# A mixture's slot-by-token one-hots: transposed on TensorE, or compared from a row of token numbers

## The chip, the cores and the metric

One core of a Trainium2 chip runs the whole program in one launch. The metric is the device time of that launch in microseconds (us), as the median of several runs; a run of the kernel before and runs of the changed kernel are made on the same chip. All numbers below are in us unless marked otherwise.

## What is computed

Two transformer layers on x of shape (4, 256, 128), 1024 tokens of 128 features: attention to a context, a mixture of experts, attention again, a second mixture. The change lies in the first mixture:

```python
def _L0_ffn_ref(x, gate_w, gate_b, w1, w2, w3, ws1, ws2, ws3):
    E, K, CAP = 64, 6, 64
    xf = x.reshape(-1, D); T = xf.shape[0]                    # 1024 tokens
    scores = softmax(xf @ gate_w.T, axis=-1)
    _, idx = top_k(scores + gate_b, K)
    weights = take_along_axis(scores, idx, axis=1)
    flat_e = idx.reshape(-1); order = argsort(flat_e); se = flat_e[order]
    counts = bincount(flat_e, length=E); starts = cumsum(counts) - counts
    pos = arange(T * K) - starts[se]; tok = order // K
    xb = zeros((E, CAP, D)).at[se, pos].set(xf[tok], mode='drop')
    h = silu(einsum('ecd,eid->eci', xb, w1)) * einsum('ecd,eid->eci', xb, w3)
    yb = einsum('eci,edi->ecd', h, w2)
    valid = pos < CAP
    contrib = yb[se, minimum(pos, CAP - 1)]
    y = zeros_like(xf).at[tok].add(contrib * (weights.reshape(-1)[order] * valid)[:, None])
    z = silu(xf @ ws1.T) * (xf @ ws3.T) @ ws2.T               # shared experts
    return y + z
```

Each of the 64 experts has 64 slots, each slot one token or none.

## The kernel before

Every engine has one instruction stream written out by hand, and the streams meet in semaphores: an instruction waits until a counter has reached a value, and an instruction that ends raises one. Nothing is reordered.

**Groups.** The 64 experts go in eight groups of eight (`NG`, `GE`): 512 slots per group, in four blocks of 128 slots (`NPAIR`, index j; the code's pairs of experts). For a group g the kernel does this:

- VectorE, `dispatch` (line 1654): the token-by-slot one-hots, 128 tokens by 512 slots for each of the 8 chunks of tokens, by comparing ranks with slot numbers, in two halves of chunks. They stand in a ring of four buffers (`onehots`, line 191; `RINGH`).
- TensorE, `slot_numbers` (line 1124): one-hots times `sparts` gives each slot its weight (in three parts) and its token's number (in two parts), into bank 2. VectorE, `slot_values` (1670), sums the parts into `wslot`, `token_f` and the integer `slot_token`.
- GpSimd (line 635): four indirect DMAs gather the tokens' rows from DRAM into `xg`. TensorE, `gathered_transposes` (1099), transposes them into bank 7; ScalarE, `gathered` (822), copies them into `xb`.
- TensorE, `hidden` (1136): 16 products with w1 and w3 into banks 5 and 6. ScalarE takes Silu (843), VectorE multiplies by the other half and the weight into `gv` (1710). TensorE, `hidden_transposes` (1158), puts gv transposed into bank 7, ScalarE copies it into `gT` (852), and `outputs` (1169) multiplies by w2 into bank 7.
- ScalarE copies the outputs as the high part `yh` (856), VectorE subtracts for the low part `yl` (1723). TensorE, `combine` (1107), adds the outputs back to the tokens in banks 0 and 1: 16 products of yh and yl with the slot-by-token one-hots `PTs` (128 slots by 1024 tokens per block).
- The `PTs` are the one-hots transposed: `dispatch_transposes(g, j)` (1149) makes eight transposes per block on TensorE into bank 3 (even j) or 4 (odd j), and VectorE (`dispatch_even`, 1683) or ScalarE (`dispatch_odd`, 830) casts them into `PTs`, one set of four.

**Order.** TensorE's loop over groups (1192 to 1209) runs hidden(g), one-hot transposes of block 0, slot_numbers(g + 2), combine(g - 1), gathered_transposes(g + 1), one-hot transposes of block 1, hidden_transposes(g), those of blocks 2 and 3, outputs(g). Bank 7 serves gathered rows, hidden rows and outputs in turn. In the helper `mm` (956) all products have the line 957. Ahead of the loop stand the first slot numbers, the rest of the shared experts (`shared_hidden`, `shared_outputs`) and group 0's gathered rows.

**SP's queue** loads the groups' weights into a ring of three (`group_weights`, 428; two DMAs of 704 KB and 352 KB). Group g from 3 on is requested when outputs(g - 3) are done (471); behind group 3's request stand three DMAs that fill buffers in DRAM for the second mixture with zeros (474 to 480). The second mixture's first weights follow (482), since they land where some of the one-hots stood.

**GpSimd** makes constants first (563 to 608), then parts of the first attention's keys (613) and the like; behind the last gather it fills buffers for the second attention (645 to 659).

## Time and profile before

| what | value |
| --- | --- |
| median of three runs | 342.66 us (342.39 to 343.57) |
| the profiled execution | 341.37 us |
| its span, first to last instruction | 339.5 us |
| busy: TensorE, VectorE, ScalarE, GpSimd | 278.0 (82%), 200.5 (59%), 145.5 (43%), 146.0 (43%) |
| mean granted clock of TensorE | 0.933 |
| the first mixture's groups, first to last output products | about 72 to 151 |

The profile is of one execution. PE is TensorE, PEld its weight loads, DVE VectorE, ACT ScalarE, POOL GpSimd, SP SyncE. Matmuls are pipelined, and a row that groups several runs from the first start to the last end, so the distance between the starts of two rows is the better measure of what a piece takes. "[idle before <-releaser]" is how long the engine did nothing before the row, and what ended that.

### The profile page before, as it was taken

The page shows a single profiled execution, that of the slowest core. Times are in us where ns is not written, and L with a number is a line of the kernel's source. Part 1 is how long each engine was busy: PE and PEld are TensorE (multiplying, and loading weights), DVE is VectorE, ACT ScalarE, POOL GpSimd, SP SyncE. Part 2 cuts the span into 40 slices and gives each one's busy share as a digit, 9 for nine tenths or more (in the row PEclk, how much of TensorE's full clock was granted, in tenths as well). Part 3 has the DMA queues.
Part 4 walks back from the last instruction along what each step waited for, and adds up shares of the span by engine and source line. Part 5 has one row for each costly group of instructions (what it writes and reads, how often), then busy time and mean ns, then how long its engine had stood idle before and what let it go on. Part 6 is the DMA issues. An engine that isn't in the chain of part 4 may idle for free.

```text
span 339.5 us, 5865 instructions
## 1 busy us (share of the span) xinstructions
PE 278.0 (82%) x2112; PEld 174.9 (52%) x2112; DVE 200.5 (59%) x543; ACT 145.5 (43%) x290; POOL 146.0 (43%) x178
## 2 busy tenths in 40 slices
PE   1996658778978888988488999996858899998993
PEld 0576325456767767866213445444315434677631
DVE  2666897465474563446597677773603461596466
ACT  1354230332253145442426667663525333676540
POOL 5873464554224318615453333333360262254630
PEclk9998975999999999999658999997897999999999
DMA  6972193549984554140636420103010002400043
GB/s 209 293 278 96 36 205 61 41 33 239 215 208 109 143 144 34 34 153 1 167 82 153 101 63 5 63 3 125 8 31 2 0 21 55 119 10 20 27 141 120
DMA packets 26105, 32.65 MB, mean 96 GB/s; under 512 B 3076, under 2 KB 18488, under 8 KB 25884
## 3 DMA queue, kind: packets, MB, share of 16 engines
q1 hardware_dynamic: 23147, 28.11, 29.9%
q0 software_dynamic: 2016, 3.22, 8.1%
q10 hardware_dynamic: 912, 0.95, 0.9%
q8 instruction: 17, 0.28, 0.3%
q14 instruction: 13, 0.10, 0.1%
HBM read 23.36 MB, written 9.59 MB: 97 GB/s over the span
## 4 chain that ended last, share of the span: by engine, by line
PE 58%; DVE 14%; ACT 8%; issue 8%; DMA 4%; POOL 3%; another core or an unknown queue 2%; ACTq 1%; DVEq 0%; SPq 0%; POOLq 0%
PE bank L957 49%; PE bank L1166 3%; DVE score L1903 2%; PE bank L1154 2%; DMA packc<-in_packc 2%; ACT pbuf L914 1%; PE bank L1311 1%; ACT ctxT L828 1%; POOL rstd L587 1%; DVE xn L1529 1%; DMA big<-q_parts 1%; DVE pbuf L1661 1%; DMA big<-ctxT 1%; PE bank L1104 1%
## 5 line engine op out<-in xcount | busy, mean ns | idle before, releaser
L640 POOL DMA_INDIRECT ew<-normalised,slot_token x32 | 32.3, 1010 | 48.8 <-DVE slot_token L1681 41.2
L1903 DVE TENSOR_REDUCE score<-bank 128x2 f32<-128x512 f32 x64 | 41.7, 687 | 15.7 <-PE bank L957 14.8
L914 ACT ACTIVATE pbuf<-bank 128x512 f32<-128x512 f32 x64 | 36.8, 600 | 22.2 <-PE bank L957 19.4
L942 ACT ACTIVATE pbuf<-bank,biases 128x512 f32<-128x512 f32 (+1 forms) x44 | 26.9, 614 | 23.8 <-PE bank L957 20.7
L1687 DVE CAST splits<-bank 128x1024 fp32r<-128x1024 bf16 x16 | 19.6, 1225 | 28.4 <-PE bank L957 21.5
L957 PE MATMUL bank<-splits,frbuf 128*128 128x512 f32 (+1 forms) x144 | 32.0, 373 | 0.8 <-ACT frbuf L856 0.8
L957 PE MATMUL bank<-ks,big 128*128 128x256 bf16 x128 | 28.5, 313 | 2.6 <-DVE score L1903 1.5
L957 PE MATMUL bank<-big,ks 128*128 128x256 bf16 x128 | 25.8, 285 | 2.2 <-ACT pbuf L914 1.8
L957 PEld LDWEIGHTS bank<-splits,frbuf 128*128 128x128 f32 x144 | 24.5, 188 | 5.1 <-ACT splits L834 1.0
L957 PE MATMUL bank<-pbuf,ew 128*128 128x512 f32 x48 | 26.0, 631 | 0.0
L957 PE MATMUL bank<-xnT,ew 128*128 128x512 f32 x48 | 25.0, 603 | 0.0
L828 ACT COPY ctxT<-bank 128x512 f32<-128x512 f32 x8 | 4.7, 586 | 40.7 <-PE bank L1104 34.5
L957 PE MATMUL bank<-pbuf,vaug 128*9 128x256 f32 x256 | 20.1, 389 | 1.3 <-issue 1.3
L957 PEld LDWEIGHTS bank<-ks,big 128*128 128x128 bf16 x128 | 9.2, 103 | 22.1 <-DVE score L1903 15.7
L587 POOL TENSOR_TENSOR rstd<-veps,mhalf 128x4 f32<-128x4 f32 (+1 forms) x10 | 9.0, 904 | 26.9 <-DVE veps L1521 23.4
L714 POOL DMA_INDIRECT dispatched<-xn,didx x16 | 15.8, 985 | 10.0 <-DVE xn L1820 5.8
L834 ACT CAST splits<-bank 128x1024 fp32r<-128x1024 bf16 x16 | 16.2, 1011 | 8.8 <-PE bank L1154 8.5
L957 PE MATMUL bank<-xnT,packa 128*88 128x512 f32 (+2 forms) x28 | 15.4, 675 | 1.5 <-ACT xnT L778 1.4
L683 POOL CAST nmp<-score 128x16 bf16<-128x16 f32 x8 | 1.6, 198 | 34.1 <-DVE score L1903 34.1
L957 PEld LDWEIGHTS bank<-big,ks 128*128 128x128 bf16 x128 | 10.7, 101 | 10.8 <-ACT pbuf L914 5.3
L726 POOL DMA_INDIRECT returned<-ctxT,big x12 | 11.7, 976 | 9.3 <-DVE ctxT L1882 5.9
L957 PE MATMUL bank<-frbuf,splits 128*128 128x320 f32 x60 | 14.0, 333 | 1.3 <-DVE frbuf L1950 1.3
(225 smaller groups left out, 577.3 us busy)
## 6 DMA issues: line engine op xcount, KB each, us to landing
big<-in_w SPq DMA_DIRECT2D x8, 704.0 KB
ew<-in_ew SPq DMA_DIRECT2D x16, 256.0 KB, 3.2
big<-in_w SPq DMA_DIRECT2D x8, 352.0 KB
ks<-k_parts SPq DMA_DIRECT2D x4, 512.0 KB, 8.5
k_parts<-parts SPq DMA_DIRECT2D x2, 768.0 KB, 5.1
q_parts<-parts SPq DMA_DIRECT2D x8, 192.0 KB, 2.4
big<-q_parts SPq DMA_DIRECT2D x3, 384.0 KB, 4.7
returned<-vbuf SPq DMA_DIRECT2D x1, 1024.0 KB
```

What stands on the lines that cost most here:

```text
L587: pool.tensor_tensor(out=rstd[:, cs], in0=veps[:, cs], in1=mhalf[:, 0:n], op=ALU.pow).then_inc(ln_rstd, 1)
L640: pool.indirect_dma_start(out=xg[:, g % 2, j, :], out_offset=None, in_=xn_dram, in_offset=bass.IndirectOffsetOnAxis(ap=slot_token[:, g % 3 ...
L714: pool.indirect_dma_start(out=disp_dram, in_=xn[:, c, :], in_offset=None, out_offset=bass.IndirectOffsetOnAxis(ap=didx[:, c, k:k + 1], axi ...
L726: pool.indirect_dma_start(out=yl_dram if last else y_dram, in_=yrow[0:n, j % 2, a, :], in_offset=None, out_offset=bass.IndirectOffsetOnAxi ...
L828: a.copy(xb[:, g % 2, :], bank[7][:, :]).then_inc(e_xb, 1)
L834: a.copy(PTs[:, j, :], bank[4][:, :].bitcast(BF16)).then_inc(e_PTa, 1)
L914: a.activation(prob1[:, e % NPROB, :], bank[2 + e % 2][:, :], ACT.Exp).then_inc(a_exp, 1)
L942: a.activation(act[:, n % 4, 0:w], bank[n % 3][:, 0:w], ACT.Gelu, bias=bias).then_inc(f_act, 1)
L957: return pe.matmul(out_, lhsT, rhs, start=start, stop=stop, skip_group_check=True)
L1166: ins = pe.transpose(bank[7][0:I0, chunk(j)], gv[:, j, :], ident[:, :])
L1687: v.tensor_copy(PTs[:, j, :], bank[3][:, :].bitcast(BF16)).then_inc(e_PTv, 1)
L1903: v.tensor_reduce(nm1[:, c, 2 * hp:2 * hp + 2], bank[m % 2][:, :].rearrange("p (h k) -> p h k", h=2), X, ALU.max, negate=True).then_inc(a_ ...
```

## The change

The slot-by-token one-hots are no longer transposed. A row of token numbers 0 to 1023 (`iota_t`) is made once on GpSimd and compared with each slot's token number (`token_f`, one per partition): VectorE does this for blocks 0 and 2 in one operation (is_equal), ScalarE for blocks 1 and 3 in two (the distance |token - number|, then max(0, 1 - distance)). `PTs` becomes two sets, `token_f` a ring of three, the one-hots a ring of three. Gathered rows are transposed into bank 3 and hidden rows into bank 4, which the one-hots' transposes leave free, and bank 7 holds outputs alone. On TensorE combine is split into its two banks, with the hidden rows' transposes between them; ahead of the loop, group 0's gathered rows and hidden products come before the shared outputs.

```diff
@@ -46,7 +46,8 @@
 LOWEST = -3.0e38
-RINGH = 4
+RINGH = 3
+EVEN, ODD = (0, 2), (1, 3)
...
@@ -189,8 +191,7 @@
         onehots = [pbuf[:, 0, :], pbuf[:, 1, :],
-                   ew[:, :, :, :].rearrange("p r i f -> p (r i f)")[:, 0:2048].bitcast(BF16),
-                    qkbuf[:, :, :].rearrange("p a t -> p (a t)").bitcast(BF16)]
+                   ew[:, :, :, :].rearrange("p r i f -> p (r i f)")[:, 0:2048].bitcast(BF16)]
...
@@ -228,10 +229,10 @@
         xb = ctxT[:, :].rearrange("p (a s) -> p a s", a=2)
-        PTs = splits[:, 0:4 * T].rearrange("p (j t) -> p j t", j=4)
+        PTs = splits[:, 0:2 * NPAIR * T].rearrange("p (r j t) -> p r j t", r=2, j=NPAIR)
         wslot = sb("wslot", [P, 3, NPAIR])
         slot_token = sb("slot_token", [P, 3, NPAIR], U32)
-        token_f = sb("token_f", [P, NPAIR])
+        token_f = sb("token_f", [P, 3, NPAIR])
...
@@ -479,7 +480,7 @@
                                  view(zrow, (0, T // P), (1, P))).then_inc(z_out, 16)
-            sp.wait_ge(e_T, NPAIR * (NG - 1))
+            sp.wait_ge(e_xgT, NG - 1)
...
@@ -607,6 +609,10 @@
                     base=-E1 * part, pattern=[[-1, E1], [0, P]], channel_multiplier=1))
+            chained(pool.iota(iota_t[:, :].bitcast(I32), pattern=[[1, T]], base=0,
+                              channel_multiplier=0))
+            pool.tensor_copy(iota_t[:, :], iota_t[:, :].bitcast(I32)).then_inc(c_tok, 1)
...
@@ -825,16 +831,24 @@
                     a.wait_ge(e_H, 2 * (g - 1))
-                a.copy(xb[:, g % 2, :], bank[7][:, :]).then_inc(e_xb, 1)
-            def dispatch_odd(g, j):
-                a.wait_ge(e_T, NPAIR * g + j + 1)
-                if g >= 1:
-                    a.wait_ge(e_comb, g)
-                a.copy(PTs[:, j, :], bank[4][:, :].bitcast(BF16)).then_inc(e_PTa, 1)
-            dispatch_odd(0, 1)
+                a.copy(xb[:, g % 2, :], bank[3][:, :]).then_inc(e_xb, 1)
+            def token_distance(g, j):
+                a.wait_ge(e_id, g + 1)
+                if g >= 2:
+                    a.wait_ge(e_comb, g - 1)
+                a.activation(PTs[:, g % 2, j, :], iota_t[:, :], ACT.Abs,
+                             bias=token_f[:, g % 3, j:j + 1], scale=-1.0).then_inc(e_PTd, 1)
+            def token_onehot(g, j):
+                a.wait_ge(e_PTd, len(ODD) * g + ODD.index(j) + 1)
+                a.activation(PTs[:, g % 2, j, :], PTs[:, g % 2, j, :].bitcast(F32), ACT.Relu,
+                             bias=one[:, 0:1], scale=-1.0).then_inc(e_PTa, 1)
             gathered(0)
+            a.wait_ge(c_tok, 1)
...
@@ -844,14 +858,15 @@
                                  ACT.Silu).then_inc(e_sil, 1)
+                token_distance(g, ODD[0])
+                token_onehot(g, ODD[0])
+                token_distance(g, ODD[1])
+                a.wait_ge(e_gTp, g + 1)
+                a.copy(gT[:, :, :], bank[4][0:I0, :].rearrange(
+                    "p (j s) -> p j s", j=NPAIR)).then_inc(e_gT, 1)
+                token_onehot(g, ODD[1])
                 if g + 1 < NG:
                     gathered(g + 1)
-                if g >= 1:
-                    dispatch_odd(g, 1)
-                a.wait_ge(e_gTp, g + 1)
-                a.copy(gT[:, :, :], bank[7][0:I0, :].rearrange(
-                    "p (j s) -> p j s", j=NPAIR)).then_inc(e_gT, 1)
-                dispatch_odd(g, 3)
...
@@ -1098,28 +1113,26 @@
                 pe.wait_ge(e_xg[g % 2], 16 * NPAIR * (g // 2 + 1))
-                if g >= 2:
-                    pe.wait_ge(e_yl, g - 1)
                 for j in range(NPAIR):
-                    ins = pe.transpose(bank[7][:, chunk(j)], xg[:, g % 2, j, :], ident[:, :])
+                    ins = pe.transpose(bank[3][:, chunk(j)], xg[:, g % 2, j, :], ident[:, :])
                 ins.then_inc(e_xgT, 1)
-            def combine(g, b=None):
-                pe.wait_ge(e_PTa, 2 * (g + 1))
-                pe.wait_ge(e_PTv, 2 * (g + 1))
-                for i in range(2) if b is None else [b % 2]:
-                    for y, ready in ((yh, e_yh), (yl, e_yl)):
-                        pe.wait_ge(ready, g + 1)
-                        for j in range(NPAIR):
-                            if b is None:
-                                out_, slots = bank[i][:, :], two_batches(PTs[:, j, :], i)
-                            else:
-                                out_ = bank[i][:, b // 2 * TB:(b // 2 + 1) * TB]
-                                slots = PTs[:, j, batch(b)]
-                            ins = mm(out_, y[:, j, :], slots, start=False,
-                                     stop=(g == NG - 1 and j == NPAIR - 1 and y is yl))
-                ins.then_inc(e_comb, 1)
+            def combine(g, i, b=None):
+                pe.wait_ge(e_PTa, len(ODD) * (g + 1))
+                pe.wait_ge(e_PTv, len(EVEN) * (g + 1))
+                for y, ready in ((yh, e_yh), (yl, e_yl)):
+                    pe.wait_ge(ready, g + 1)
+                    for j in range(NPAIR):
+                        if b is None:
+                            out_, slots = bank[i][:, :], two_batches(PTs[:, g % 2, j, :], i)
+                        else:
+                            out_ = bank[i][:, b // 2 * TB:(b // 2 + 1) * TB]
+                            slots = PTs[:, g % 2, j, batch(b)]
+                        ins = mm(out_, y[:, j, :], slots, start=False,
+                                 stop=(g == NG - 1 and j == NPAIR - 1 and y is yl))
+                if i == 1 or b is not None:
+                    ins.then_inc(e_comb, 1)
...
@@ -1146,28 +1159,16 @@
                         ins.then_inc(e_H, 1)
-            def dispatch_transposes(g, j):
-                if 2 * g + j // 2:
-                    pe.wait_ge((e_PTv, e_PTa)[j % 2], 2 * g + j // 2)
-                for c in range(NC):
-                    ins = pe.transpose(bank[3 + j % 2][:, :].bitcast(BF16)[:, chunk(c)],
-                                       onehot(g, c, j), identb[:, :])
-                ins.then_inc(e_T, 1)
             def hidden_transposes(g):
                 pe.wait_ge(e_gv, g + 1)
-                if g + 1 < NG:
-                    pe.wait_ge(e_xb, g + 2)
-                else:
-                    pe.wait_ge(e_yl, g)
                 for j in range(NPAIR):
-                    ins = pe.transpose(bank[7][0:I0, chunk(j)], gv[:, j, :], ident[:, :])
+                    ins = pe.transpose(bank[4][0:I0, chunk(j)], gv[:, j, :], ident[:, :])
                 ins.then_inc(e_gTp, 1)
             def outputs(g):
                 pe.wait_ge(e_gT, g + 1)
+                if g >= 1:
+                    pe.wait_ge(e_yl, g)
...
@@ -1177,8 +1178,6 @@
             slot_numbers(0)
-            dispatch_transposes(0, 0)
-            dispatch_transposes(0, 1)
...
@@ -1186,26 +1185,24 @@
             pe.wait_ge(ld_small, 64)
+            gathered_transposes(0)
+            hidden(0)
             pe.wait_ge(sh_sb, 4)
             shared_outputs(0)
-            gathered_transposes(0)
             for g in range(NG):
-                hidden(g)
                 if g >= 1:
-                    dispatch_transposes(g, 0)
+                    hidden(g)
                 if g + 2 < NG:
                     slot_numbers(g + 2)
                 if g == 0:
                     shared_outputs(1)
                 else:
-                    combine(g - 1)
+                    combine(g - 1, 0)
+                hidden_transposes(g)
+                if g >= 1:
+                    combine(g - 1, 1)
                 if g + 1 < NG:
                     gathered_transposes(g + 1)
-                if g >= 1:
-                    dispatch_transposes(g, 1)
-                hidden_transposes(g)
-                dispatch_transposes(g, 2)
-                dispatch_transposes(g, 3)
...
@@ -1219,7 +1216,7 @@
                     pe.wait_ge(z_sb, b - 1)
-                combine(NG - 1, b)
+                combine(NG - 1, b % 2, b)
...
@@ -1653,10 +1650,8 @@
             def dispatch(g, chunks=range(NC)):
-                if g == RINGH - 1:
-                    v.wait_ge(sh_out, 2)
                 if g >= RINGH:
-                    v.wait_ge(e_T, NPAIR * (g - RINGH + 1))
+                    v.wait_ge(e_W, g - RINGH + 1)
...
@@ -1670,21 +1665,25 @@
                 v.wait_ge(e_W, g + 1)
+                if g >= 3:
+                    v.wait_ge(e_PTa, len(ODD) * (g - 2))
                 for s in range(2):
                     ps = slice(64 * s, 64 * s + 64)
                     v.reduce_sum(wslot[ps, g % 3, :],
                                  view(bank[2][ps, NW * s:NW * s + 1], (2 * NW, NPAIR), (1, 3)), X)
                     ins = v.reduce_sum(
-                        token_f[ps, :],
+                        token_f[ps, g % 3, :],
                         view(bank[2][ps, NW * s + 3:NW * s + 4], (2 * NW, NPAIR), (1, 2)), X)
                 chained(ins)
-                v.tensor_copy(slot_token[:, g % 3, :], token_f[:, :]).then_inc(e_id, 1)
-            def dispatch_even(g, j):
-                v.wait_ge(e_T, NPAIR * g + j + 1)
-                if g >= 1:
-                    v.wait_ge(e_comb, g)
-                v.tensor_copy(PTs[:, j, :], bank[3][:, :].bitcast(BF16)).then_inc(e_PTv, 1)
+                v.tensor_copy(slot_token[:, g % 3, :], token_f[:, g % 3, :]).then_inc(e_id, 1)
+            def token_onehot(g, j):
+                v.wait_ge(e_id, g + 1)
+                if g >= 2:
+                    v.wait_ge(e_comb, g - 1)
+                v.tensor_scalar(PTs[:, g % 2, j, :], iota_t[:, :], token_f[:, g % 3, j:j + 1], None,
+                                ALU.is_equal).then_inc(e_PTv, 1)
...
@@ -1693,12 +1692,11 @@
             slot_values(1)
-            dispatch_even(0, 0)
             shared_product(2)
             dispatch(2, range(0, 4))
             shared_product(3)
             dispatch(2, range(4, 8))
-            slot_values(2)
+            v.wait_ge(c_tok, 1)
...
@@ -1711,19 +1709,17 @@
                 ins.then_inc(e_gv, 1)
-                if g >= 1:
-                    if g + 2 < NG:
-                        slot_values(g + 2)
-                    dispatch_even(g, 0)
+                if g + 2 < NG:
+                    slot_values(g + 2)
+                for j in EVEN:
+                    token_onehot(g, j)
                 if g + 3 < NG:
                     dispatch(g + 3, range(0, 4))
-                dispatch_even(g, 2)
+                    dispatch(g + 3, range(4, 8))
                 v.wait_ge(e_yh, g + 1)
                 v.tensor_tensor(out=yl, in0=bank[7][:, :].rearrange("p (j d) -> p j d", j=NPAIR),
                                 in1=yh.bitcast(F32), op=ALU.subtract).then_inc(e_yl, 1)
-                if g + 3 < NG:
-                    dispatch(g + 3, range(4, 8))
```

## Rows read from the trace of the kernel before

**Rows 1.** The page's chain that ended last, by engine.

```profile
PE 58%; DVE 14%; ACT 8%; issue 8%; DMA 4%; POOL 3%; another core or an unknown queue 2%; ACTq 1%; DVEq 0%; SPq 0%; POOLq 0%
```

**Rows 2.** Windows: length, busy per engine (instructions), granted clock, DMA share, GB/s.

```profile
50.00:72.00 22.00, 17.26 (x174) 10.58 (x174) 14.10 (x32) 4.48 (x8) 11.81 (x13) 0.80 0.44 52
...
97.08:108.98 11.90, 10.12 (x120) 8.45 (x120) 6.93 (x15) 4.31 (x8) 3.78 (x4) 1.00 0.72 152
...
142.03:150.96 8.93, 8.44 (x87) 6.96 (x85) 4.10 (x8) 3.73 (x6) 1.80 (x1) 1.00 0.52 178
```

**Rows 3.** Timeline of TensorE: start, us, engine, line, operation, count, idle before.

```profile
97.08 1.09 PE L957 MATMUL bank<-big,parts 88*64 88x128 f32 x16 [0.37 <-ACT parts L852]
98.00 1.36 PE L957 MATMUL bank<-big,ctxT 128*64 128x176 f32 x16
99.30 0.62 PE L1154 MATMUL bank<-identb,qkbuf 128*128 128x128 bf16 x8
100.72 0.96 PE L957 MATMUL bank<-sparts,pbuf 128*128 128x10 bf16 x32 [0.80 <-DVE pbuf L1661]
101.54 3.90 PE L957 MATMUL bank<-splits,frbuf 128*128 128x512 f32 x16
105.28 0.60 PE L1104 MATMUL bank<-ident,ew 128*128 128x128 f32 x4
105.72 0.61 PE L1154 MATMUL bank<-identb,qkbuf 128*128 128x128 bf16 x8
106.64 0.61 PE L1166 MATMUL bank<-ident,parts 128*88 128x128 f32 x4 [0.32 <-ACT ctxT L828]
```

**Rows 4.** Timeline of ScalarE in the same step.

```profile
99.42 0.32 ACT L843 ACTIVATE parts<-bank 128x176 f32<-128x176 f32 x1 [0.28 <-PE bank L957]
...
108.35 0.58 ACT L852 COPY parts<-bank 88x512 f32<-88x512 f32 x1 [0.41 <-PE bank L1166]
```

**Rows 5.** Groups by line and shape: busy, mean ns, idle before.

```profile
L942 ACT ACTIVATE pbuf<-bank,biases 128x512 f32<-128x512 f32 x24 | 16.4, 688 | 23.8 <-PE bank L957 20.7 <-issue 3.1
L834 ACT CAST splits<-bank 128x1024 fp32r<-128x1024 bf16 x16 | 16.2, 1011 | 8.8 <-PE bank L1154 8.5 <-issue 0.3
...
L1687 DVE CAST splits<-bank 128x1024 fp32r<-128x1024 bf16 x16 | 19.6, 1225 | 28.4 <-PE bank L957 21.5 <-PE bank L1154 6.8
...
L1553 DVE TENSOR_SCALAR qkbuf<-bank,biases 128x512 f32<-128x512 f32 x2 | 1.5, 751 | 2.6 <-PE bank L957 2.6
```

**Rows 6.** Timeline of TensorE where group 0 begins.

```profile
62.14 1.96 PE L957 MATMUL bank<-qkbuf,ws 88*128 88x512 f32 x4 [1.51 <-DVE qkbuf L1630]
...
65.21 1.41 PE L957 MATMUL bank<-big,ctxT 128*64 128x176 f32 x16 [0.68 <-ACT ctxT L828]
```

**Rows 7.** Timeline of GpSimd in the first 20 us.

```profile
10.54 1.73 POOL L596 CAST sparts<-token_i 128x1024 bf16<-128x1024 int32 x1
...
19.07 0.62 POOL L613 CAST parts<-ra 128x512 bf16<-128x512 f32 x1 [2.20 <-DVE ra L1541]
```

**Rows 8.** Timeline of SP: request for group 4's weights.

```profile
89.76 1.99 SPq L431 DMA_DIRECT2D big<-in_w  x1
```

**Rows 9.** DMA: a request on the page; queues at 83.1:90.1 and 93:100.

```profile
big<-in_w SPq DMA_DIRECT2D x8, 704.0 KB
...
q0 software_dynamic: 115, 0.22, 19.8%
...
q1 hardware_dynamic: 353, 1.17, 56.0%
```

**Rows 10.** Timelines of VectorE and GpSimd: one-hots and gather requests.

```profile
69.45 1.23 DVE L1661 TENSOR_TENSOR qkbuf<-packc,iota_s 128x2048 bf16<-128x2048 bf16 x1 [0.19 <-PE bank L957]
...
69.79 1.71 POOL L640 DMA_INDIRECT ew<-normalised,slot_token  x1 [0.30 <-issue]
...
118.34 0.94 POOL L640 DMA_INDIRECT ew<-normalised,slot_token  x1 [0.30 <-issue]
```

**Rows 11.** Groups by line and shape, ScalarE: a table load.

```profile
L805 ACT ACT_TABLE_LOAD x1 | 1.3, 1283 | 0.0
```

10 lines of the change are left out of this document (6 added, 4 removed).

## The prediction, as it was put on record

> **What bounds the kernel now.** I read the chain of waits on the page first: 58% of it is TensorE, so time is won where TensorE either works less or waits less [rows 1]. The change lies in the first mixture. I cut that stage into windows at the start of each group's output products (the stage's groups are numbered 0 to 7). Output products of group 0 start at 72.0 and those of group 7 at 151.0, so seven steps from group to group take 79.0. Four of them take about 11.9 each, and in such a one TensorE is busy 10.1, VectorE 6.93, ScalarE 4.31 and GpSimd 3.78 of 11.90; the granted clock is 1.00, the full 2.4 GHz [rows 2]. The last two steps have no slot numbers left to make and are shorter.
>
> Then the timeline of TensorE in one such step, from start to start [rows 3]: output products 0.92 (97.08 to 98.00), hidden products 1.30, slot numbers 0.82 (100.72 to 101.54), combine 3.74 (to 105.28), transposes of the gathered rows 0.44 (to 105.72), and transposes of the hidden rows the same 0.44, being four of the same kind. That is 7.66 of work that the change keeps. The one-hot transposes come four times, each 0.62 with its drain (0.16, as the gathered rows' 0.60 exceeds their 0.44), so about 0.45 of issue: 1.8. The rest, 11.9 - 7.7 - 1.8 = 2.4, is waiting and draining, and the reader should see for whom. 0.80 before the slot numbers, on VectorE, which makes the second half of the one-hots only after its last subtraction; 0.32 before the hidden rows' transposes, on ScalarE emptying bank 7, which gathered rows, hidden rows and outputs share; the rest before the last one-hot transposes and the outputs, on copies out of banks 3 and 4.
>
> ScalarE's rows of the same step show why [rows 4]: its copy of the hidden rows starts at 108.35 and waited for TensorE although the four transposes (106.64, 0.61 long) look done at 107.25. So their signal reached ScalarE about 1.1 late. I don't know why, and keep 1.1 as the price of a late signal.
>
> **The change, part by part.** *Removed:* the four one-hot transposes per group on TensorE (1.8), two casts on ScalarE (1.01 each) and two on VectorE (1.22 each) [rows 5], and the waits between them.
>
> *Added on ScalarE:* four activations of 128x1024 per group (absolute value, then 1 - that, cut at zero). No row has this shape. Plain, it is 1.01 (the cast of 1024). An activation with a bias per partition took 0.688 at 512 where a copy of 512 took 0.58 [rows 4], 0.11 more; so I take 1.12. Bounds: 1.01, and 1.38 (twice the 0.688). ScalarE then works 4.31 - 2.02 + 4.48 = 6.8 per group.
>
> *Added on VectorE:* two compares of 128x1024. Bounds: 0.61 (half the cast) and 1.50 (twice the 0.751 of a two-step operation on 512); I take the cast's 1.22, the same element count. VectorE stays near 6.9; its one-hots for the group after next now all come before the last subtraction, so the slot numbers find them ready and the 0.80 goes.
>
> *The new step, walked with these numbers, zero at the first slot number product.* TensorE: slot numbers to 0.82, first half of combine to 2.69, hidden rows' transposes to 3.13, second half to 5.00, gathered rows' transposes to 5.44, outputs to 6.36, next hidden products to 7.66. ScalarE: second Silu ends at 0.44 (99.42 + 0.32 - 99.30); three activations to about 3.9; copy of the hidden rows 3.9 to 4.5, by then transposed; fourth activation to 5.6; copy of the gathered rows 5.65 to 6.23; the next hidden products need it at 6.36. Both paths give 7.7. If the hidden rows' signal is again 1.1 late, ScalarE is 0.4 later throughout. I take 8.0 for a step, bounds 7.7 and 8.8 (activations at 1.38 add 4 x 0.26). What is late next is ScalarE's copy of the gathered rows. The steps without slot numbers: about 6.9 and 7.6, as ScalarE's four activations don't shrink. The step from group 0 to 1: 8.5, as its copy of gathered rows has no earlier step to hide in.
>
> *Own banks* (3 for gathered rows, 4 for hidden rows) remove the 0.32 and let the order above run. The new waits are all on things a step old or more: the outputs on the last subtraction, the one-hots of both engines on the combine two groups back, the token numbers on ScalarE's one-hots three groups back: 0. Only ScalarE's second activation of each pair waits on the first, with the copies of hidden and gathered rows queued behind it; that wait is in the walk.
>
> *Prologue.* Group 0's gathered rows and hidden products move ahead of the shared outputs. TensorE idled 1.51 before those, for VectorE, and 0.68 before the hidden products, for the copy [rows 6]. The moved work fills both: 2.2 at best. Against it, 16 transposes vanish from a stretch where the clock averaged 0.80 [rows 2]; a later rise would cost as much as a piece like the shared outputs (1.96) run at half the clock. I take 2.0 (bounds +2.2 and -2.0).
>
> *GpSimd:* a row of token numbers is made early (a counter and a conversion). The nearest conversion of 1024 numbers took 1.73; GpSimd then idles 2.20 before its next copy [rows 7]. The pair may overrun by some tenths, onto copies that VectorE uses only several steps later: 0; without that cover up to 1.
>
> *SP:* the next layer's weights wait for the gathered rows' transposes instead of the one-hots'; they only go earlier, behind group 7's weights: 0.
>
> *Transfers.* Faster groups need their inputs sooner. Group 4's weights are requested at 89.76, late because SP issues long zero fills before them [rows 8]. They are 704 KB and half as much again, 1.08 million bytes, and from 93 to 100 the hardware queue moved 1.17 MB, so they land near 100; and on the software queue 0.22 MB were still moving from 83.1, after the last request for group 3's gathered rows, to 90.1: 7 late [rows 9]. In the new walk group 4's hidden products are due at 70.0 + 8.5 + 16.0 + 0.9 = 95.4. The fills start 2 earlier with group 0, so the weights land near 98: I charge 2.0 (bounds 0 and 4.6, landing at 100 as now). Group 3's rows are due at 70.0 + 16.5 - 0.4 = 86.1. Their requests follow group 1's slot numbers (zero of that step 72.7; read by VectorE at about 2.3; four requests of 0.94 with 0.3 between, 4.7 [rows 10]): 79.7, and 7 later is 86.7, inside the same stall.
>
> **Sum.** Output products of group 0 at 72.0 - 2.0 = 70.0; steps 8.5 + 4 x 8.0 + 6.9 + 7.6 = 55.0; stall 2.0; group 7 at 127.0 instead of 151.0: 24.0 less. What follows is the same work and moves as a block; first to be late there would be GpSimd, whose fills behind the last gathers have less room. The profiled execution took 341.37 in all (its span and 1.9 around), so 317.4 by its own time; the median of three runs is 1.3 above it: 318.7.
>
> **A rule against the change.** GpSimd issues each group's four gathers while VectorE is busiest. The rows: a gather issue that starts inside VectorE's one-hot operation takes 1.71, one that starts before it 0.94 [rows 10]. The Trainium skill (SBUF — State Buffer, "Who interferes with whom") says that a VectorE copy or compare with one input, source and result in SBUF, in a two-port mode holds a port that GpSimd's descriptor writing needs, for the whole instruction; the old casts read PSUM, the new compares read SBUF, so by it the change adds such locks, and the 1.71 agrees that VectorE can hold a gather up. By it the time is rival (a)'s; by the gathers that take 0.94 it is the sum's.
>
> **Rivals.** (a) *Transfers set the pace.* Four gathers at 1.71 with 0.3 between take 7.7 instead of 4.7: 3.0 later. In a free step that is hidden: the rows are due a whole step after. In groups 3 and 4, whose transfers already collide with the fills, rows then land up to 3.6 late (86.7 + 3.0 against 86.1), group 4's the same, and the weights at 100: about 4 more than forecast, 322.7. For: rows 9 and 10. Against: the last steps have queues to spare. Chance 0.20.
>
> (b) *Only the columns are saved.* If ScalarE or VectorE in order stays the pace and the 2.4 of waits only changes place, each step gains 1.8: 7 x 1.8 = 12.6, so 330. For: late signals of unknown cause. Against: each wait named above has lost its reason. Chance 0.08.
>
> (c) *ScalarE becomes the bound* by swapping function tables between Silu and the new functions: a load took 1.28 [rows 11], two per group on ScalarE's path, 7 x 2.6 = 18, so 337. The Trainium skill (ScalarE: Activation LUTs, "Table sets: the hidden batching unit") says absolute value and the cut at zero are in every set, so by it no load comes; no row here shows that. Chance 0.06.
>
> (d) *Slower than before: the lower clock.* If TensorE were granted 1.2 GHz through the loop, 7.7 becomes 15.3 and seven steps about 50 more: 369. It is slower than before once about half the loop runs so. For: 0.80 between 50 and 72 [rows 2]. Against: the loop shows 1.00 with TensorE busy 10.1 of 11.9, and the new one leaves it less idle. Chance 0.03.
>
> (e) *The change doesn't do what it says* (waits tie the new order to the old pace, no gain within 0.3%): 0.01.
>
> **How the numbers follow.** The forecast has 0.62. Below it: steps at 7.7 and no stall, about 4 less, 314.7. Above: rival (a), and activations at 1.38 in part. The range 313.5 to 326 leaves out (b), (c), (d), (e) and little else. Faster by over 0.3% (about what a measurement of this kernel can tell from no change): 0.96; within: 0.01; slower: 0.03.
>
> **What would show it.** Right: no one-hot transposes; output products about 8 apart, TensorE waiting under 0.5 a step; activations of 1024 near 1.1, compares at or under 1.2; a wait on a transfer before group 3's gathered rows or group 4's hidden products and nowhere else. Wrong: ScalarE's copy of the gathered rows released late in every step (b, c); gather issues over 1.3 throughout and waits for rows in every step (a beyond its price); a granted clock under 1.00 in the loop (d); steps above 9.

## The result, and the profile after

The changed kernel takes 330.55 us (median of ten runs, 329.10 to 332.85) where the kernel before takes 343.09 on the same chip (340.91 to 344.19): a ratio of 0.9638, 95% interval 0.9608 to 0.9668. That is 12.5 less. The forecast was 24.0 less, 318.7, and 330.55 lies above its range. The profiled execution took 329.7 in all, with a span of 328.0 (339.5 before).

From the page of the changed kernel, the chain that ended last by engine and by line, and four groups (line, engine, operation, out<-in, count | busy, mean ns of one | idle before and what ended it):

```profile
PE 49%; DMA 14%; DVE 13%; issue 9%; POOL 6%; ACT 5%; another core or an unknown queue 2%; ACTq 1%; SPq 0%; DVEq 0%; POOLq 0%
PE bank L972 44%; DMA ew<-normalised,slot_token 10%; POOL ew L646 3%; DVE score L1899 2%; DMA packc<-in_packc 2%; POOL rstd L589 1%; ACT pbuf L929 1%; PE bank L1117 1%; PE bank L1308 1%; DMA big<-q_parts 1%; DVE xn L1526 1%; DMA big<-ctxT 1%; DVE st L1513 1%; PE bank L1439 1%
...
L847 ACT ACTIVATE splits<-splits,one 128x1024 fp32r<-128x1024 f32 x16 | 18.4, 1152 | 0.3
L841 ACT ACTIVATE splits<-iota_t,token_f 128x1024 fp32r<-128x1024 f32 x16 | 18.3, 1142 | 0.0
...
L1685 DVE TENSOR_SCALAR splits<-iota_t,token_f 128x1024 fp32r<-128x1024 f32 x16 | 16.9, 1096 | 0.0
...
L1117 PE MATMUL bank<-ident,ew 128*128 128x128 f32 x32 | 5.5, 297 | 13.1 <-DMA ew<-normalised,slot_token 13.1
```

Against [rows 1], TensorE fell from 58% of the chain to 49% and transfers rose from 4% to 14%; 10 of the 14 are one transfer, `ew<-normalised,slot_token`, the gathered rows. The last line says who waits: TensorE's transposes of those rows, 13.1 in all. The new activations, which no row of [rows 5] had in their shape, take 1.14 and 1.15.

For [rows 2], the same stage in windows from output products to output products (length, busy time of PE, PEld, DVE, ACT and POOL with instructions, granted clock, DMA share, GB/s), and the six us behind the longest wait:

```profile
71.03:87.84 16.81, 8.67 (x88) 6.72 (x88) 7.30 (x16) 7.33 (x10) 8.68 (x7) 0.83 0.99 163
87.84:97.68 9.84, 9.84 (x90) 8.06 (x89) 5.71 (x14) 6.55 (x9) 2.70 (x2) 0.76 0.93 248
97.68:107.68 10.00, 8.13 (x90) 6.52 (x89) 5.93 (x15) 6.46 (x9) 5.61 (x6) 1.00 0.68 147
107.68:115.46 7.78, 7.78 (x89) 6.52 (x89) 5.68 (x14) 6.46 (x9) 3.57 (x3) 1.00 0.76 165
115.46:125.05 9.59, 8.09 (x90) 6.52 (x89) 3.68 (x13) 6.45 (x9) 5.22 (x6) 1.00 0.69 150
125.05:132.12 7.07, 7.01 (x57) 5.72 (x57) 4.83 (x6) 6.00 (x9) 7.03 (x2) 1.00 0.83 165
132.12:139.99 7.87, 6.61 (x53) 5.21 (x53) 6.41 (x9) 6.93 (x10) 5.15 (x3) 1.00 0.22 71
...
86.80:92.90 6.10, 6.10 (x67) 4.95 (x68) 0.97 (x3) 2.17 (x5) 0.00 (x0) 0.53 0.93 181
```

Group 7's output products start at 139.99; before it was 150.96 and the forecast was 127.0. One step, 7.78, has TensorE busy all through, as walked; steps of 9.6 to 16.8 stand beside it. TensorE's timeline, for [rows 3], shows why (start, us, line, operation; in brackets the idle time before and what ended it):

```profile
62.68 0.63 PE L1117 MATMUL bank<-ident,ew 128*128 128x128 f32 x4 [1.97 <-DMA ew<-normalised,slot_token]
...
86.80 1.12 PE L1117 MATMUL bank<-ident,ew 128*128 128x128 f32 x4 [7.71 <-DMA ew<-normalised,slot_token]
87.84 1.98 PE L972 MATMUL bank<-big,parts 88*64 88x128 f32 x16
89.61 2.56 PE L972 MATMUL bank<-big,ctxT 128*64 128x176 f32 x16
...
107.09 0.66 PE L1117 MATMUL bank<-ident,ew 128*128 128x128 f32 x4 [1.87 <-DMA ew<-normalised,slot_token]
107.68 1.09 PE L972 MATMUL bank<-big,parts 88*64 88x128 f32 x16
108.60 1.36 PE L972 MATMUL bank<-big,ctxT 128*64 128x176 f32 x16
...
124.45 0.66 PE L1117 MATMUL bank<-ident,ew 128*128 128x128 f32 x4 [1.50 <-DMA ew<-normalised,slot_token]
...
135.69 2.08 PE L972 MATMUL bank<-splits,frbuf 128*128 128x512 f32 x8 [1.26 <-issue]
```

The rows waited for at 62.68 are group 0's, ahead of the stage; at 86.80 group 2's, at 107.09 group 4's, at 124.45 group 6's. While TensorE idled ahead of 86.80 the granted clock fell from 1.00 to 0.50, the lower of its two levels (1.2 GHz), at about 82.2, and it rose again at about 92.5, with TensorE busy from 86.80 on. From the start of the output products to the end of the hidden products went 4.26 (87.84 to 92.10) instead of 2.22 (107.68 to 109.90): 2.0 more. The 1.26 at 135.69 is VectorE's, below.

The timelines of SP, GpSimd and VectorE around the long wait, for [rows 8] and [rows 10]: requests, and the operation that the second gather request met.

```profile
72.16 0.35 SPq L432 DMA_DIRECT2D big<-in_w  x1
...
73.00 0.97 SPq L476 DMA_DIRECT2D dispatched<-vbuf  x1
74.01 2.37 SPq L478 DMA_DIRECT2D returned<-vbuf  x1
76.42 13.62 SPq L480 DMA_DIRECT2D returned_last<-vbuf  x1
90.08 2.39 SPq L432 DMA_DIRECT2D big<-in_w  x1
...
69.11 1.20 POOL L646 DMA_INDIRECT ew<-normalised,slot_token  x1 [2.59 <-DVE slot_token L1678]
70.62 2.63 POOL L646 DMA_INDIRECT ew<-normalised,slot_token  x1 [0.30 <-issue]
73.55 0.94 POOL L646 DMA_INDIRECT ew<-normalised,slot_token  x1 [0.30 <-issue]
74.79 0.94 POOL L646 DMA_INDIRECT ew<-normalised,slot_token  x1 [0.30 <-issue]
...
70.08 2.35 DVE L1656 TENSOR_TENSOR pbuf<-packc,iota_s 128x2048 bf16<-128x2048 bf16 x2
```

Group 3's weights (72.16) and the three zero fills (73.00 to 90.04) go out while group 2's rows are being requested (to 75.73). The semaphore events of the gathers say when rows had landed, and how long after the last request:

```
group:            2      3      4      5      6      7
before         78.49  91.31 104.18 110.83 122.20 135.16
  after last    4.49   8.29   8.74   3.44   2.91   3.94
changed        86.75  92.25 107.05 112.08 124.41 130.77
  after last   11.02   9.09   7.07   3.53   6.64   5.01
```

So rows came late in the kernel before as well (8.3 and 8.7 for groups 3 and 4), but a step of 11.9 hid it. In the changed kernel they come late for group 2, whose rows are due first.

### The profile page after: what moved, and what is told of

Read it like the earlier page. It is cut to its first block, busy times and chain, and to the rows that moved or that the text cites. A ratio compares the mean times of both kernels' runs of the same rounds, so it can differ in the third digit from the quotient of the medians.

```text
span 328.0 us, 5373 instructions
## 1 busy us (share of the span) xinstructions
PE 264.4 (81%) x1856; PEld 161.6 (49%) x1856; DVE 196.0 (60%) x543; ACT 162.9 (50%) x306; POOL 153.7 (47%) x181
## 3 DMA queue, kind: packets, MB, share of 16 engines
HBM read 23.36 MB, written 9.59 MB: 100 GB/s over the span
## 4 chain that ended last, share of the span: by engine, by line
PE 49%; DMA 14%; DVE 13%; issue 9%; POOL 6%; ACT 5%; another core or an unknown queue 2%; ACTq 1%; SPq 0%; DVEq 0%; POOLq 0%
PE bank L972 44%; DMA ew<-normalised,slot_token 10%; POOL ew L646 3%; DVE score L1899 2%; DMA packc<-in_packc 2%; POOL rstd L589 1%; ACT pbuf L929 1%; PE bank L1117 1%; PE bank L1308 1%; DMA big<-q_parts 1%; DVE xn L1526 1%; DMA big<-ctxT 1%; DVE st L1513 1%; PE bank L1439 1%
## 5 line engine op out<-in xcount | busy, mean ns | idle before, releaser
L646 POOL DMA_INDIRECT ew<-normalised,slot_token x32 | 37.9, 1183 | 37.7 <-DVE slot_token L1678 30.1
L972 PE MATMUL bank<-splits,frbuf 128*128 128x512 f32 (+1 forms) x144 | 33.9, 378 | 2.1 <-issue 1.3
L1721 DVE TENSOR_TENSOR frbuf<-bank,frbuf 128x512 fp32r<-128x512 f32 x8 | 5.5, 689 | 25.9 <-ACT frbuf L871 22.1
L847 ACT ACTIVATE splits<-splits,one 128x1024 fp32r<-128x1024 f32 x16 | 18.4, 1152 | 0.3
L841 ACT ACTIVATE splits<-iota_t,token_f 128x1024 fp32r<-128x1024 f32 x16 | 18.3, 1142 | 0.0
L1685 DVE TENSOR_SCALAR splits<-iota_t,token_f 128x1024 fp32r<-128x1024 f32 x16 | 16.9, 1096 | 0.0
L1117 PE MATMUL bank<-ident,ew 128*128 128x128 f32 x32 | 5.5, 297 | 13.1 <-DMA ew<-normalised,slot_token 13.1
```

The costliest lines, as they stand in the source:

```text
L646: pool.indirect_dma_start(out=xg[:, g % 2, j, :], out_offset=None, in_=xn_dram, in_offset=bass.IndirectOffsetOnAxis(ap=slot_token[:, g % 3 ...
L841: a.activation(PTs[:, g % 2, j, :], iota_t[:, :], ACT.Abs, bias=token_f[:, g % 3, j:j + 1], scale=-1.0).then_inc(e_PTd, 1)
L847: a.activation(PTs[:, g % 2, j, :], PTs[:, g % 2, j, :].bitcast(F32), ACT.Relu, bias=one[:, 0:1], scale=-1.0).then_inc(e_PTa, 1)
L972: return pe.matmul(out_, lhsT, rhs, start=start, stop=stop, skip_group_check=True)
L1117: ins = pe.transpose(bank[3][:, chunk(j)], xg[:, g % 2, j, :], ident[:, :])
L1685: v.tensor_scalar(PTs[:, g % 2, j, :], iota_t[:, :], token_f[:, g % 3, j:j + 1], None, ALU.is_equal).then_inc(e_PTv, 1)
```

## The experiments

The theory: the missing 13.0 (139.99 against 127.0) is waiting for rows whose transfers share the engines with fills and weights, and what the clock does after it. The rivals: the requests themselves, stretched by VectorE; requests that come too late in a step; GpSimd's memsets, which fill on-chip tiles for the second attention and may hold VectorE up (the long one writes ones into three rows of the tile `ks`). In the table "e5: e4, ..." means the edits of e4 and the one named.

| run | median | before, same chip | ratio (95%) |
| --- | --- | --- | --- |
| changed kernel | 330.55 | 343.09 | 0.964 (0.961 to 0.967) |
| e1: zero fills early | 324.49 | 343.14 | 0.945 (0.938 to 0.953) |
| e2: kernel before, fills early | 342.85 | 343.14 | 1.000 (0.997 to 1.004) |
| e3: e1, compares cut in two | 328.09 | 343.14 | 0.957 (0.950 to 0.963) |
| e4: e1, slot numbers early | 321.56 | 343.14 | 0.937 (0.931 to 0.942) |
| e5: e4, weights behind rows | 318.48 | 342.55 | 0.928 (0.923 to 0.933) |
| e6: e5, memset in quarters | 323.76 | 342.55 | 0.944 (0.940 to 0.948) |
| e7: changed kernel, weights and fills behind rows | 330.10 | 342.55 | 0.962 (0.960 to 0.965) |
| e8: e1, memset in quarters | 323.74 | 342.55 | 0.946 (0.943 to 0.949) |
| e9: e5, next layer's weights behind rows too | 318.53 | 343.57 | 0.926 (0.921 to 0.932) |
| e10: e9, ones in ks by a transfer | 318.83 | 343.57 | 0.928 (0.924 to 0.933) |
| e11: kernel before, all loads behind rows | 342.57 | 343.57 | 0.998 (0.994 to 1.001) |
| e12: e4, group 3's weights alone behind rows, ones by a transfer | 316.83 | 342.72 | 0.924 (0.920 to 0.927) |
| e13: e12 with the memset | 317.00 | 342.72 | 0.926 (0.922 to 0.930) |

### The fills: e1, e2 and e7

```diff
+            sp.wait_ge(z_row, 2)                      # e1, e2: SP, ahead of the copy of xn
+            sp.dma_start(disp_dram..., view(zrow, ...)).then_inc(z_out, 16)
+            sp.dma_start(y_dram..., view(zrow, ...)).then_inc(z_out, 16)
+            sp.dma_start(yl_dram..., view(zrow, ...)).then_inc(z_out, 16)
             for h2 in range(2):
...
                 group_weights(g)
-                if g == RING0:
-                    (the same three)
```

The zeros stand in a tile of their own, which GpSimd fills early as well (not shown).

> The changed kernel, with the three zero fills requested on SP behind the keys' parts (near 28) instead of behind group 3's weights (near 73), out of a tile of zeros of their own. Theory 1, the fills: group 2's gathered rows landed 11 after their last request because weights and fills shared the transfer engines with them. Then TensorE's wait of 7.71 for group 2's rows falls under 1, the slow output and hidden products behind it (1.77 and 2.5 instead of 0.92 and 1.30) are quick again, output products of group 1 start near 79.5 and those of group 7 near 131: 320 to 322. Theory 2, the requests: GpSimd's second request for group 2 took 2.63 beside VectorE's operations, and that is what made the rows late. Then the wait stays above 4 and the time at 327 or more.

> The kernel before, with the same move of the zero fills. Theory 1 with its point that only the faster kernel meets the fills: in the kernel before group 2's rows had landed at 77.3, before the fills moved, so nothing is won: within 1.5 of 342. Rival: the fills cost the kernel before as well, through group 3's rows and group 4's weights, and the gain of the first run is no part of what this change lost: 3 to 5 less.

e1 is 6.1 below the changed kernel, e2 is equal to the kernel before. TensorE's timeline in e1:

```profile
81.69 0.66 PE L1116 MATMUL bank<-ident,ew 128*128 128x128 f32 x4 [2.27 <-DMA ew<-normalised,slot_token]
```

TensorE's wait for group 2's rows fell from 7.71 to 2.27, not under 1, and group 7's output products start at 135.20, not 131. Of these 5.4, 4.3 is the time from the last request to the landing (11.0 to 6.7). The other 1.1 is the second request, which took 1.49 here and 2.63 in the profiled execution of the changed kernel; nothing shows that the fills did that. In e2 the rows of groups 3 and 4 land 3.0 and 3.5 after their last request instead of 8.3 and 8.7, so the fills had delayed them, and no time is won. The fills are the largest single part of the loss, and a cost that only the faster kernel pays. They are not all of it: in e1 group 2's rows still land 6.7 after their last request, and groups 4 and 6 wait 1.99 and 2.02.

```diff
                 sp.wait_ge(e_Y, g - RING0 + 1)        # e7 (and e5)
+                sp.wait_ge(e_xg[(g - 1) % 2], 16 * NPAIR * ((g - 1) // 2 + 1))
                 group_weights(g)
```

> The changed kernel with nothing but this: SP waits for group g-1's gathered rows before it requests group g's weights, so the zero fills too come behind group 2's rows. Theory 1: group 2's wait of 7.71 goes at once, but the fills, now from about 78 on, meet group 3's rows and group 4's weights, as the forecast had it: a wait of 2 to 5 there, time 323 to 327. Rival: fills cost only where they stand ahead of rows in a queue; then no such wait, 319 to 321.

In e7 the fills are where they were and merely start 5.7 later (78.65). TensorE's timeline:

```profile
90.88 1.11 PE L1118 MATMUL bank<-ident,ew 128*128 128x128 f32 x4 [3.85 <-DMA ew<-normalised,slot_token]
...
105.37 2.62 PE L973 MATMUL bank<-big,ctxT 128*64 128x176 f32 x16 [3.43 <-issue]
```

Group 2's wait is gone; group 3's rows cost 3.85 and the hidden products of group 4, whose weights SP could request only between 91.33 and 97.59 and whose last packets landed at 105.28, come 3.43 late. This is the very collision that the forecast named; the two waits, 7.3 together, cost about as much as the one that happened, and the time stays at 330.10, above what was expected. Group 7's rows cost 1.74 more; that is no cost of the fills, as e5 below, which has them early, waits there too. So moving the fills within this stage only moves the loss.

### Requests and VectorE: e3 and e4

```diff
-                v.tensor_scalar(PTs[:, g % 2, j, :], iota_t[:, :], ...)             # e3
+                v.tensor_scalar(view(PTs[:, g % 2, j, 0:1], (341, 3), (1, 341)), iota_t[:, 0:T - 1], ...)
+                v.tensor_scalar(PTs[:, g % 2, j, T - 1:T], iota_t[:, T - 1:T], ...)
```

> The first run (fills early), with VectorE's compares cut into 1023 and 1 columns, the 1023 written as 3 by 341, so that the operation can't go at double rate. Theory 3, a lock both ways: at double rate a compare and GpSimd exclude each other. Then a compare takes near 1.2 instead of 0.7; the first request for rows of a group, 1.20 when it starts beside the compares, takes 0.94; and the compares of group 6, which took 6.82 beside GpSimd's memset of ks, take 2.5 there. Time within 1.5 of the first run's: 0.5 a step more work on VectorE, 1.3 won at group 6. Rival: the long compare waited for something else and stays above 5.

The edit did not do what it was made for: the instruction in the trace has one run of 1023 columns, not 3 by 341, and took 0.75, as 1024 had. Beside the memset group 6's two long compares took 5.19 and 2.25. But it put two short operations more on VectorE in each step, and the requests changed. From the timelines of VectorE, GpSimd and TensorE:

```profile
69.70 0.20 DVE L1687 TENSOR_SCALAR splits<-iota_t,token_f 128x1 fp32r<-128x1 f32 x1
...
69.40 1.29 POOL L645 DMA_INDIRECT ew<-normalised,slot_token  x1 [2.72 <-DVE slot_token L1677]
70.99 2.79 POOL L645 DMA_INDIRECT ew<-normalised,slot_token  x1 [0.30 <-issue]
...
91.24 0.84 PE L1116 MATMUL bank<-ident,ew 128*128 128x128 f32 x4 [2.56 <-DMA ew<-normalised,slot_token]
```

The first request began inside a compare and ended at 70.69, 0.79 after the end of the one-column compare behind it (69.90). The second requests grew from 1.49 to 2.79, waits for rows came in four steps (1.33, 2.56, 2.49, 1.42), and the run is 3.6 slower than e1, where within 1.5 was expected. Longer requests are a part of that, not shown to be all: the rows of groups 3, 5 and 7 also landed 6.2 to 6.5 after their last request, where e1 has 3.0 to 4.4. Which mode of VectorE holds the requests was not separated.

```diff
+                if g + 2 < NG:                        # e4: TensorE; VectorE reads them before gv
+                    slot_numbers(g + 2)
                 if g >= 1:
                     hidden(g)
-                if g + 2 < NG:
-                    slot_numbers(g + 2)
```

> The first run (fills early), with slot numbers of group g+2 made ahead of the hidden products of group g on TensorE, and read on VectorE ahead of the products with Silu, so that the rows are requested some 1.3 to 1.5 earlier in each step. Theory 4: with the fills gone, groups 4 and 6 still wait 1.87 and 1.50 for rows because requests come too late in a step. Then these waits fall under 0.5 and the time is 2.5 to 3.5 below the first run's. Rival: the rows stand behind the next weights in the transfer engines whatever the moment of the request; the waits stay, and the time is within 1 of the first run's.

The trace does as expected: after group 2 no transpose of rows waits any more, and rows of groups 3 to 6 land 2.3 to 3.8 after their last request. The median is 2.9 below e1's, but the two intervals overlap, so the time alone doesn't settle the gain. Left is group 2's wait, 1.79, and the slow clock behind it.

### Weights against rows: e5, e9 and e12

> The run with early fills and early slot numbers, and in it SP requests the weights of group g (3 to 7) only when the gathered rows of group g-1 have landed. Theory 5: what is left of the wait for group 2's rows (1.79) is group 3's weights, 1.08 MB requested at 72.5 and moved ahead of rows whose last request came at 74.9. Then that wait falls under 0.4, the output and hidden products behind it, which took 1.95 and 2.62 after it instead of 1.09 and 1.41, are quick, and outputs of groups 1 to 2 are 8.0 apart instead of 10.84: 4 less than that run, 317.5. Rival: the weights come too late for hidden products in their turn, with waits of 1 to 3 in some steps: 319 or more.

e5 is e4 with the edit of e7. Two of its steps and the one that fails, in windows with the columns as above:

```profile
70.33:79.21 8.88, 8.30 (x89) 6.50 (x89) 6.63 (x16) 6.50 (x10) 6.00 (x6) 1.00 0.51 51
79.21:87.49 8.28, 8.19 (x89) 6.65 (x89) 6.26 (x15) 6.72 (x10) 4.78 (x5) 1.00 0.72 178
...
111.58:121.51 9.93, 7.31 (x58) 5.63 (x57) 7.71 (x7) 6.81 (x10) 9.80 (x3) 1.00 0.88 216
```

and TensorE's timeline in the last:

```profile
120.92 0.66 PE L1117 MATMUL bank<-ident,ew 128*128 128x128 f32 x4 [2.62 <-DMA ew<-normalised,slot_token]
```

Group 2's wait is gone, the clock is 1.00 in all seven steps, and 3.1 are won (ratios 0.937 and 0.928, whose intervals just touch). New is a wait of 2.62 for group 7's rows, which I put down to the next layer's weights:

```diff
             sp.wait_ge(e_xgT, NG - 1)                 # e9
+            sp.wait_ge(e_xg[1], 16 * NPAIR * (NG // 2))
             for i in range(RING1):
```

> The run with early fills, early slot numbers and rows ahead of weights, and the first weights of the second mixture too are requested only behind group 7's rows. Theory 5 again: the wait of 2.62 for group 7's rows in that run came from these weights (1 MB, requested at 111.7 to 115, before the rows had landed). Then the wait falls under 0.5; the compares of group 6, held by GpSimd's memset, then cost the 1.07 that they cost in the run with early slot numbers: output products of group 7 at 126 to 126.5 and 316 to 317 in all. Rival: the rows themselves are late, and the wait stays above 1.5.

That was wrong. TensorE's timeline in e9:

```profile
121.92 0.66 PE L1118 MATMUL bank<-ident,ew 128*128 128x128 f32 x4 [2.03 <-DMA ew<-normalised,slot_token]
```

The wait stays at 2.03 and the time at 318.53. What stood beside group 7's rows (requested 108.95 to 113.80) were group 7's own weights, which the edit of e5 had put off to 112.65, when group 6's rows had landed. Holding all weights makes each load meet the next group's rows: those of groups 3 to 7 land 4.2 to 8.7 after their last request in e5, and 2.3 to 5.0 in e4. So the hold was cut to the one load that needs it:

```diff
                 sp.wait_ge(e_Y, g - RING0 + 1)        # e12, e13, on e4
+                if g == RING0:
+                    sp.wait_ge(e_xg[0], 16 * NPAIR * 2)
                 group_weights(g)
```

> Early fills, early slot numbers, the ones in ks by a transfer, and only group 3's weights requested behind the gathered rows (group 2's); all later weights are requested as in the changed kernel, when their buffer is free. Theory 6: holding every group's weights made each of them collide with the next group's rows, which landed 4.0, 4.6, 6.5, 7.9 and 7.5 after their last request (groups 3 to 7 less one), where with early slot numbers alone they landed 2.3 to 3.8 after it. Then no wait for rows above 0.5 is left in any step, groups 2 to 5 are 8.0 apart, output products of group 7 at 126, and the time is 315 to 316.5. Rival: rows of some later group are late all the same, and it is again 318 to 319.

Its steps, columns as above:

```profile
72.13:81.07 8.94, 8.29 (x89) 6.50 (x89) 6.62 (x16) 6.50 (x10) 5.99 (x6) 1.00 0.53 42
81.07:90.25 9.18, 8.39 (x90) 6.57 (x89) 6.62 (x15) 7.19 (x10) 5.29 (x6) 1.00 0.92 232
90.25:98.28 8.03, 8.03 (x89) 6.58 (x88) 5.56 (x14) 6.11 (x9) 4.27 (x5) 1.00 0.91 207
...
114.34:121.44 7.10, 7.10 (x57) 5.71 (x56) 2.98 (x7) 6.42 (x10) 2.45 (x2) 1.00 0.83 177
121.44:128.09 6.65, 6.65 (x54) 5.21 (x53) 2.97 (x7) 6.01 (x10) 1.80 (x1) 1.00 0.24 81
```

One wait for rows is left in these steps, 0.57 (group 3's), group 7's rows no longer wait, and 316.83 is the lowest median of all runs, 7.6% under the kernel before. Its interval overlaps those of e5, e9 and e10, so that it beats them is not shown; that those waits are gone is. Group 7's output products start at 128.09 and not 126, as this execution began group 0 at 72.13; from group 0 to group 7 it takes 55.96, where the forecast had 55.0 for steps alone.

> The kernel before, with the fills early and all weights behind the rows, as in the first run of this call. If it is the change that made transfers matter, because a step of 8 leaves rows no room and one of 11.9 did, nothing is won: within 1 of 342. Rival: the order of transfers is worth something by itself, 2 or more.

e11 puts the same order of transfers (early fills, all loads held) into the kernel before: 342.57 against 343.57, whose interval reaches from a gain of 0.6% to a loss of 0.1%. Nothing that can be told from no change: rows and weights had room there.

### GpSimd's memset: e6, e8, e10 and e13

VectorE's compares of group 6 in the changed kernel, and GpSimd's memset of ks beside them:

```profile
128.76 6.82 DVE L1685 TENSOR_SCALAR splits<-iota_t,token_f 128x1024 fp32r<-128x1024 f32 x2
...
125.80 6.95 POOL L651 MEMSET ks<- 3x8192 int32 x1
132.80 4.53 POOL L656 MEMSET big<- 64x2048 f32 x2
```

The two take 1.41 together elsewhere. Here they take 6.82, and the combine behind them is late (the 1.26 at 135.69).

```diff
                             ap=slot_token[:, g % 3, j:j + 1], axis=0)).then_inc(e_xg[g % 2], 16)
+                if 2 <= g < 6:                        # e6, e8: a quarter behind each request
+                    at = (g - 2) * NH // 4
+                    chained(pool.memset(ks[KROWS:KROWS + 3, at:at + NH // 4, :]..., ones_pair))
```

> The first run (early fills) with the memset of ks in quarters behind the requests of groups 2 to 5 and nothing else. Theory 3: group 6's compares take 1.4 instead of 6.29, the 0.63 ahead of group 6's combine goes, and what VectorE does behind them is earlier: 0.5 to 1.5 less than the first run. Rival: within 0.3 of it, as compares that end late are not what combine waits for.

> The run before this one (rows ahead of weights) with GpSimd's memset of ks (6.95 long, behind the last request) cut into quarters behind the requests of groups 2 to 5. Theory 3, the other way round: the memset keeps VectorE's compares of group 6 waiting. Then their 6.73 becomes 1.4, the wait of 1.07 ahead of group 6's combine goes, and the time is 1 to 2 less. Rival: the memset of big that follows takes its place, or the quarters delay requests: within 0.5.

In both the compares of group 6 took 1.41, so the memset had held them. But nothing that can be told was won (e8: 0.946, e1: 0.945), and e6 is 5.3 above e5: the quarters now hold something else. VectorE, GpSimd and TensorE in e6:

```profile
75.57 0.65 DVE L1681 CAST slot_token<-token_f 128x4 uint32<-128x4 f32 x1
84.57 1.38 DVE L1681 CAST slot_token<-token_f 128x4 uint32<-128x4 f32 x1
...
74.39 1.81 POOL L653 MEMSET ks<- 3x2048 int32 x1
78.30 3.33 POOL L647 DMA_INDIRECT ew<-normalised,slot_token  x1 [0.30 <-issue]
84.13 1.80 POOL L653 MEMSET ks<- 3x2048 int32 x1
...
87.00 0.64 PE L1168 MATMUL bank<-ident,parts 128*88 128x128 f32 x4 [1.50 <-DVE parts L1713]
```

A cast of 128x4 takes 0.17 elsewhere (68.67 in the changed kernel). Here it takes 0.65 and 1.38 and ends as the quarter ends (76.20, 85.93). VectorE's products (`gv`) stand behind that cast, and TensorE waits for them before the hidden rows' transposes, 1.5 in each of three steps, which are 9.7 long. The requests are later too (the first 6.19 after group 0's outputs, 5.23 in e5; the second takes 3.33), but until group 7's no rows are waited for.

```diff
+            sp.dma_start(ks[KROWS:KROWS + 3, ...], view(ones[0:3, :], ...)).then_inc(ks_in, 16)   # e10, e12
-            chained(pool.memset(ks[KROWS:KROWS + 3, :, :].bitcast(I32), ones_pair))
```

> The run before this one (all loads behind rows), with the ones in ks written by a transfer of 98 KB on SP near 44 instead of GpSimd's memset of 6.95. Theory 3: no memset stands beside the compares of group 6; they take 1.4, and the 1.07 before the combine goes: 1 to 1.5 less than that run, 315. Rival: the memset of big takes the place of the other; no change within 0.4.

> The same with GpSimd's memset of ks as in the changed kernel. Theory 3 by itself, with no wait for rows beside it: the compares of group 6 take 6.7 again, combine of group 6 waits 1.07 and the time is 1 to 1.5 above the other run of this call. Rival: within 0.4 of it.

Without the memset the compares take 1.41 (e10, e12). With it they take 6.67 and the combine of group 6 waits 1.11 (e13), as expected; the time doesn't follow: 317.00 against 316.83 and 318.83 against 318.53. The mechanism is shown, a gain from taking it away is not: in e10 rows of groups 5 and 6 came late instead (1.14 and 0.83), in e12 those of group 3.

## Why the prediction was wrong, and where it was right

**The step that failed is the one on transfers.** "The fills start 2 earlier with group 0" was nearly so (73.00 against 74.68), but I asked only what that does to group 3's rows and group 4's weights and charged 2.0, bounds 0 to 4.6. Group 2's rows got no due time. By the forecast's own numbers it is 70.0 + 8.5 - 0.4 = 78.1, and in the kernel before they landed at 78.49, after it. Their requests don't move ahead with the change (group 2's slot numbers come after the shared outputs as before; the last request ended at 75.73, before at 74.00), while the fills come 1.7 earlier. It cost 7.71, and 2.0 more at the lower clock. The fills are not the only actor: with them gone 2.27 is left (e1) or 1.79 (e4), and none once group 3's weights wait for the rows as well (e5).

**The sentence "in a free step that is hidden: the rows are due a whole step after" failed too.** Group 4's last request ended at 99.98; TensorE was free for the rows at 105.22 (107.09 less 1.87). That is 5.2 of room, and rows landed 7.07 after. Groups 4 and 6 waited 1.87 and 1.50. The four requests of a group had been put at 4.7; they took 5.5, group 2's 6.6. In e4 the requests start 3.4 after the outputs of a group (104.58 against 101.18) where they start 5.4 after them in the changed kernel (103.05 against 97.68), and rows are in time.

**The sum, term by term.** Group 0 at 71.03 for 70.0: 1.0 more; but counted from the first slot numbers (52.00, 51.58 before) the prologue won 1.4, of the 2.0 forecast; group 0's rows, moved ahead, were waited for too (1.97 at 62.68), a wait that the forecast did not have. First step 16.81 for 8.5: 8.3. Second 9.84 for 8.0: 1.8, the clock. Third 10.00 and fifth 9.59 for 8.0: 3.6. Fourth 7.78: -0.2. The last two 7.07 and 7.87 for 6.9 and 7.6: 0.4. Together 15.0, less the 2.0 charged for a stall that did not come by itself, as group 2's wait left group 3's rows and group 4's weights time to land: the 13.0 between 127.0 and 139.99.

**Right:** the walk. A step with nothing late takes 7.78 here and 8.03 in e12, forecast 8.0 with bounds 7.7 and 8.8; the last two 7.10 and 6.65 there. Activations 1.14 and 1.15 for 1.12. VectorE's compares took 0.75 (two 1.41), inside the bounds 0.61 to 1.50 but not the 1.22 taken; VectorE was late for one combine alone, group 6's. GpSimd's new row cost nothing: it still idled 1.49 before its next copy. No table load stands at the new activations, as the Trainium skill (ScalarE: Activation LUTs, "Table sets: the hidden batching unit") says of functions in every set. The outputs' new wait, own banks and the ring of token numbers cost TensorE no time. The late signal that the forecast priced at 1.1 showed once more (group 3's slot numbers end at 74.85 on TensorE and VectorE takes them at 76.68; in e1 75.18 and 75.89); it cost nothing here, and its cause stays open. From group 7's output products to the end the span is 188.0, before 188.5, so what follows did move as a block.

**The rivals.** (a) had the right actor, transfers, and a third of its price (4 over the forecast for 12): it too looked at groups 3 and 4. (b) gave 330 and would seem to have been right; its mechanism was not, and the number is chance: the old steps' waits did not change place, as 7.78 and e12's 8.03 show them gone. (c) did not occur. (d) had a point: the clock did fall, but inside the long wait and not in a loop that is busy, and the seven steps of e5 and e12 are granted 1.00 throughout. A wait's length alone doesn't decide it: behind 1.79 in e4 the clock fell to 0.50, behind 2.62 in e5 it did not. What decides stays open. The rule that I held against the change, that VectorE can hold up GpSimd's requests, was true in groups 2 to 6: first and second request of a group took 1.20 and 1.49 to 2.63 for 0.94 (of group 7 only the first, 1.21). In e4, requested ahead of the compares, the first takes 0.95 from group 3 on and the rows are in time.

With fills, group 3's weights and requests rearranged (e12) the change gives 316.83, 1.9 under the forecast.

## What to carry to other kernels

When a loop is made faster, give every input of every early step a new due time, and set it against the landing time that the trace shows with other transfers beside it; a transfer that "lands a step early" has just lost part of that step. Requests that can wait (fills, loads for a later stage) belong where the queues are idle, and the few loads that can't should follow the small transfers that someone waits for; holding all of them back only moves the collision. An operation of GpSimd in on-chip memory and one of VectorE can hold each other up: look for a short operation with a long row, and at what ends when it ends.
